# An adaptive linear layer and an int8 feed-forward product: factors of batch 2, first loads, warm-up and last tiles reordered

### What is the reference?

```python
# x (16, 512, 512) f32; w = cond_8 (16, 8); W_base, rhs (512, 512); As (8, 16, 512); Bs (8, 512, 16)
out  = einsum('btc,oc->bto', x, W_base) + b_base
h    = einsum('btc,erc->bter', x, As)
lora = einsum('bter,eor,be->bto', h, Bs, w)
y    = out + lora * 2.0
y_scale = max(|y|, over the row) / 127
f_scale = max(|rhs|, over the column) / 127
acc = int8(round(y / y_scale)) @ int8(round(rhs / f_scale))
return x + acc * y_scale * f_scale
```

### Which lines change?

The factors of batch 2 (`gate_a(2, 0)`, `gated_a_hi(2, 0)`, `gated_a_lo(2, 0)`) are made ahead of the first batch's rows, and not between its tiles. The first two chunks of the weights and the first two tiles of tokens are loaded as pieces of 256 KB. The warm-up has ten matmuls in place of eight, on a 128x128 tile read four times over. The first product chunks, VectorE's maxima of the feed-forward weights and one seed on ScalarE change places. At the end, tile 62's product with the feed-forward weights comes ahead of the transposes of tile 63, and its residual and store come ahead of those of tile 63.

```diff
-        warm = sb("warm", [P, O], bf16)
+        warm = sb("warm", [P, P], bf16)
...
             sp.dma_start(lora_sb[:], lora).then_inc(lora_in, 16)
-            for h in range(2):
-                sp.dma_start(w_base[:, 2 * h:2 * h + 2], ...).then_inc(w_in[h], 16)
-                if h == 0:
-                    load_first_tiles(0)
+            for i in range(2):
+                load_weights(i, i, i + 1)
+                load_first_tiles(i, i, i + 1)
+            load_weights(2, 2, KC)
             sp.dma_start(bias_all[:], bias).then_inc(bias_in, 16)
-            load_first_tiles(1)
+            load_first_tiles(2, 2, NT)
...
# SyncE, end
+            sp.wait_ge(last_out_set, 1)
+            sp.dma_start(last_rows[:, 2], out_sb[:, 1, 2]).then_inc(last_stored[2], 16)
             for h in range(2):
                 cols = slice(h * N // 2, (h + 1) * N // 2)
-                sp.wait_ge(last_out_set, h + 1)
+                sp.wait_ge(last_out_set, h + 2)
                 sp.dma_start(last_rows[:, 3, cols], out_sb[:, 1, 3, cols]).then_inc(last_stored[3 + h], 16)
-            sp.wait_ge(last_out_set, 3)
-            sp.dma_start(last_rows[:, 2], out_sb[:, 1, 2]).then_inc(last_stored[2], 16)
...
# TensorE
-            for ps in (*w_ps, *y_ps, *z_ps):
-                nc.tensor.matmul(ps[:], warm[:, 0:P], warm[:], start=True, stop=True).then_inc(warmed, 1)
+            for ps in (*w_ps, *y_ps, *z_ps, *z_ps):
+                nc.tensor.matmul(ps[:], warm[:], warm[:].unsqueeze(1).to_broadcast([P, O // P, P]),
+                                 start=True, stop=True).then_inc(warmed, 1)
...
             first_product_chunk(0, 0)
             first_product_chunk(0, 1)
             first_product_chunk(1, 0)
-            first_product_chunk(0, 2)
-            first_product_chunk(0, 3)
-            for k in range(1, KC):
-                first_product_chunk(1, k)
+            first_product_chunk(1, 1)
+            for t in range(2):
+                for k in range(2, KC):
+                    first_product_chunk(t, k)
...
             last_int8_product(1, w_ps[0])
-            last_transposes(1, NT - 1)
             pe.wait_ge(last_q_t_set, 1)
             last_int8_product(2, w_ps[1])
+            last_transposes(1, NT - 1)
...
# ScalarE
             weights_hi(0, 0, 0)
+            first_tokens_hi(1)
             weights_hi(1, 0, 1)
-            first_tokens_hi(1)
             gated_a_hi(1, 1)
...
             first_tokens_hi(3)
+            gated_a_hi(2, 0)
...
             weights_hi(NT + 1, 1, 1)
+            first_seed_w(NT + 2, 2)
             seed_y(3, 3)
             integers(0, 0)
-            first_seed_w(NT + 2, 2)
...
             take_ffn_weights()
-            gated_a_hi(2, 0)
...
# VectorE
-            dve.wait_ge(w_in[0], 16)
+            dve.wait_ge(w_in[1], 16)
             seed_w(1, 1)
...
+                gate_a(2, 0)
+                ffn_max(0)
                 rows(0, 0)
-                ffn_max(0)
                 ffn_max(1)
+                ffn_max(2)
                 weights_lo(NT, 1, 0)
                 weights_lo(NT + 1, 1, 1)
-                ffn_max(2)
                 ffn_max(3)
                 ffn_scales()
                 rows(1, 1)
                 weights_lo(NT + 2, 1, 2)
-                gate_a(2, 0)
...
             last_dequantize(z_last[:, 0], w_ps[1], 2, TILES - 1)
+            dve.wait_ge(z_set, TILES - 1)
+            nc.vector.tensor_tensor(out_sb[:, 1, 2], z_last[:, 0], x_res[:, 1, 2], ALU.add).then_inc(last_out_set, 1)
...
-            nc.vector.tensor_tensor(out_sb[:, 1, 2], z_last[:, 0], x_res[:, 1, 2], ALU.add).then_inc(last_out_set, 1)
...
# GpSimd
             tokens_lo(3, 0, 3)
+            gated_a_lo(2, 0)
...
-                        if t == (1 if first and s == 0 else 2) and not last:
+                        if t == 2 and not (last or first and s == 0):
                             gated_a_lo(b + 2, s)
```

More of the change, by code:

```diff
@@ L97, in adaln_ffn_kernel @@
         lora_in, bias_in = sem("lora_in"), sem("bias_in")
-        w_in = [sem(f"w_in{h}") for h in range(2)]
+        w_in = [sem(f"w_in{h}") for h in range(3)]
         f_in = [sem(f"f_in{h}") for h in range(2)]
-        xt_first_in = [sem(f"xt_first_in{h}") for h in range(2)]
+        xt_first_in = [sem(f"xt_first_in{h}") for h in range(3)]
         xt_in = [sem(f"xt_in{i}") for i in range(2)]
@@ L163, in store, with load_first_tiles, load_weights @@
                              ).then_inc(stored[2 * s + half], 16)
-            def load_first_tiles(h):
-                sp.dma_start(xt[:, 0, 2 * h:2 * h + 2], x_t_first[h].rearrange("p (t k c) -> p t k c", t=2, k=KC)
-                             ).then_inc(xt_first_in[h], 16)
+            def load_first_tiles(i, lo, hi):
+                src = x_t_first[lo:hi].rearrange("t p (k c) -> p t k c", k=KC)
+                sp.dma_start(xt[:, 0, lo:hi], src).then_inc(xt_first_in[i], 16)
+            def load_weights(i, lo, hi):
+                sp.dma_start(w_base[:, lo:hi], w_base_t[lo:hi].rearrange("k p o -> p k o")).then_inc(w_in[i], 16)
             sp.dma_start(lora_sb[:], lora).then_inc(lora_in, 16)
-            for h in range(2):
-                sp.dma_start(w_base[:, 2 * h:2 * h + 2], w_base_t[h].rearrange("p (k o) -> p k o", k=2)).then_inc(w_in[h], 16)
-                if h == 0:
-                    load_first_tiles(0)
+            for i in range(2):
+                load_weights(i, i, i + 1)
+                load_first_tiles(i, i, i + 1)
+            load_weights(2, 2, KC)
             sp.dma_start(bias_all[:], bias).then_inc(bias_in, 16)
-            load_first_tiles(1)
+            load_first_tiles(2, 2, NT)
             for h in range(2):
@@ L422, in first_tokens_hi @@
             def first_tokens_hi(t):
-                act.wait_ge(xt_first_in[t // 2], 16)
+                act.wait_ge(xt_first_in[min(t, 2)], 16)
                 nc.scalar.copy(xt_hi[:, 0, t], xt[:, 0, t]).then_inc(xt_hi_set, 1)
@@ L447, in first_seed_w @@
                 act.wait_ge(w_lo_set, f - 3 if f < KC + 2 else f - 1)
+                act.wait_ge(w_in[min(k, 2)], 16)
                 nc.scalar.copy(w_ps[k % 2][:], w_base[:, k]).then_inc(first_w_seed_set, 1)
@@ L561, in weights @@
                 dve.wait_ge(folded, f + 1)
-                dve.wait_ge(w_in[k // 2], 16)
+                dve.wait_ge(w_in[2], 16)
                 ps = w_bank(f, k)
@@ L771 @@
         "x_t_dram": (x_t := x.reshape(b, p, tok // p, p, c // p).transpose(0, 3, 2, 4, 1).reshape(b, p, tok * c // p)),
-        "x_t_first_dram": x_t[0].reshape(p, 2, -1).transpose(1, 0, 2),
+        "x_t_first_dram": x_t[0].reshape(p, tok // p, -1).transpose(1, 0, 2),
         "lora_dram": np.concatenate([
@@ L777 @@
             np.broadcast_to(np.asarray(cond_8).T[:, None, :], (e, r, b)).reshape(e * r, b)], axis=1),
-        "w_base_t_dram": np.asarray(L0_cond_W_base).T.reshape(p, 2, -1).transpose(1, 0, 2),
+        "w_base_t_dram": np.asarray(L0_cond_W_base).T.reshape(p, c // p, o).transpose(1, 0, 2),
         "bias_dram": np.broadcast_to(np.asarray(L0_cond_b_base), (p, o)),
```

### What did one profiled run look like?

The page is one execution under the profiler, slowest core; times in us unless marked ns, Lnnn a source line. Parts: engine busy times, 40 slices in busy tenths (PEclk is TensorE's granted clock), DMA queues, the critical chain, the costliest instruction groups (busy, mean ns, idle before and its releaser), DMA issues.

```text
span 290.9 us, 4546 instructions
## 1 busy us (share of the span) xinstructions
PE 283.1 (97%) x1256; PEld 205.9 (71%) x1256; DVE 205.3 (71%) x411; ACT 193.2 (66%) x346; POOL 180.8 (62%) x149
## 2 busy tenths in 40 slices
PE   7998999999999999999999999999999999999993
PEld 3786677777777777777777777777777777777761
DVE  4687678768578776768777676976767787665455
ACT  3889985766576576667667667666757757665431
POOL 1653586566757657665765866666585665666453
PEclk9999999999999999999999999999999999999998
DMA  7992244948868395675938656593866849436584
GB/s 284 427 409 37 63 155 135 303 159 251 193 215 264 115 308 172 222 209 190 295 113 293 194 189 226 177 311 111 264 210 192 249 128 305 161 109 190 164 287 171
DMA packets 44393, 61.47 MB, mean 211 GB/s; under 512 B 34912, under 2 KB 35168, under 8 KB 40416
## 3 DMA queue, kind: packets, MB, share of 16 engines
q1 hardware_dynamic: 44384, 61.36, 65.0%
HBM read 36.45 MB, written 16.78 MB: 183 GB/s over the span
## 4 chain that ended last, share of the span: by engine, by line
PE 96%; DMA 1%; DVE 1%; issue 1%; SPq 0%; DVEq 0%
PE y_ps L264 20%; PE y_ps L266 20%; PE y_ps L267 20%; PE z_ps L309 18%; PE w_ps L241 5%; PE w_ps L243 5%; PE w_ps L245 5%; DMA w_base<-w_base_t_dram 1%; PE w_ps L390 1%; DVE z_last L680 1%; PE w_ps L338 0%; PE z_ps L321 0%; PE z_ps L328 0%; DVE out_sb L697 0%; PE y_ps L301 0%
## 5 line engine op out<-in xcount | busy, mean ns | idle before, releaser
L709 POOL TENSOR_TENSOR xt_lo<-xt,xt_hi 128x512 fp32r<-128x512 f32 x64 | 82.2, 1286 | 93.5 <-ACT xt_hi L430 85.4
L264 PE MATMUL y_ps<-w_hi,xt_hi 128*128 128x512 f32 x256 | 100.6, 393 | 0.0
L266 PE MATMUL y_ps<-w_lo,xt_hi 128*128 128x512 f32 x256 | 99.8, 390 | 0.0
L267 PE MATMUL y_ps<-w_hi,xt_lo 128*128 128x512 f32 x256 | 99.7, 389 | 0.0
L435 ACT ACTIVATE q<-y_ps,y_inv 128x512 f32<-128x512 f32 x64 | 44.1, 689 | 65.4 <-DVE y_inv L589 65.4
L718 POOL TENSOR_TENSOR out_sb<-z,x_res 128x512 f32<-128x512 f32 x62 | 80.2, 1296 | 8.0 <-DVE z L596 8.0
L583 DVE TENSOR_REDUCE y_max<-y_ps 128x1 f32<-128x512 f32 x64 | 44.3, 692 | 53.2 <-PE y_ps L267 53.0
L309 PE MATMUL z_ps<-f_q,q_t 128*128 128x512 bf16 x244 | 58.0, 380 | 0.0
L264 PEld LDWEIGHTS y_ps<-w_hi,xt_hi 128*128 128x128 f32 x256 | 48.1, 188 | 11.5 <-issue 0.9
L573 DVE TENSOR_TENSOR w_lo<-w_ps,w_hi 128x512 fp32r<-128x512 f32 x62 | 42.5, 688 | 18.2 <-ACT w_hi L420 18.2
L266 PEld LDWEIGHTS y_ps<-w_lo,xt_hi 128*128 128x128 f32 x256 | 48.2, 188 | 10.2
(11 more groups left out here) (70 smaller groups left out, 150.0 us busy)
## 6 DMA issues: line engine op xcount, KB each, us to landing
x_res<-x_in_dram SPq DMA_DIRECT2D x16, 1024.0 KB, 6.2
xt<-x_t_dram SPq DMA_DIRECT2D x15, 1024.0 KB, 5.1
out_dram<-out_sb SPq DMA_DIRECT2D x30, 512.0 KB, 3.2
w_base<-w_base_t_dram SPq DMA_DIRECT2D x2, 512.0 KB, 5.2
xt<-x_t_first_dram SPq DMA_DIRECT2D x2, 512.0 KB, 6.3
f_raw<-ffn_w_dram SPq DMA_DIRECT2D x2, 512.0 KB, 8.3
q_t<-q_int SPq DMA_TRANSPOSE x62, 2.5
out_dram<-out_sb SPq DMA_DIRECT2D x3, 256.0 KB, 2.1
```

The lines of the kernel that those rows point to most:

```text
L264: nc.tensor.matmul(ps[:], hi, w_hi[:, s, k], start=(k == 0 and not seeded), stop=False, skip_group_check=seeded)
L266: nc.tensor.matmul(ps[:], hi, w_lo[:, s, k], start=False, stop=False, skip_group_check=seeded)
L267: return nc.tensor.matmul(ps[:], lo, w_hi[:, s, k], start=False, stop=(k == KC - 1), skip_group_check=seeded)
L709: nc.gpsimd.tensor_tensor(xt_lo[:, s, t], xt[:, s, t], xt_hi[:, s, t].bitcast(fp32), ALU.subtract).then_inc(xt_lo_set, 1)
```

### What were the times without the change?

| what | value |
|---|---|
| median of 3 runs | 293.49 us (293.32 to 293.66) |
| profiled execution, its own time | 292.75 us |
| its span | 290.9 us |
| busy: TensorE, VectorE, ScalarE, GpSimd | 97%, 71%, 66%, 62% |
| chain that ended last | TensorE 96%, DMA 1%, VectorE 1%, issue 1% |
| DMA of `w_base` in that chain, ahead of the first product | 1.26 to 5.30 us |

### Faster or slower?

The edit saved 0.59% of the run time.

| | before | changed |
|---|---|---|
| median of 9 runs each | 293.65 us (293.32 to 294.89) | 292.3 us (292.01 to 292.53) |
| ratio, with 95% interval | | 0.9941 [0.9924, 0.9958] |
| profiled execution, its own time | 292.75 us | 292.31 us |
| span | 290.9 us | 290.6 us |

The change makes the kernel faster by 1.35 us by the medians, and by 1.2 to 2.2 us by the interval. The two profiles differ by only 0.44 us, because the profiled execution of before was one of its shortest: later runs of before, 31 of them, lay between 292.58 and 295.04 us with a median of 293.51 us. The traces of before and after must therefore be compared stretch by stretch, and not by their ends.

What follows compares the result with a forecast made beforehand. The prediction took TensorE to bound the kernel, so only its time lost in the opening and the work behind its last product count. Its terms summed to 293.49 - 1.55, about 291.95 us, range 291.3 to 292.7.

Steps and rivals of the forecast that it cites:

- The factors: Before the first fold of batch 2: making its factors some 12 us earlier removes TensorE's 1.09 us wait; -1.1 us.
- The start: At the first product: an earlier, longer warm-up fills the wait for the weights, with TensorE no longer on low clock; -0.15 us.
- The order of the first chunks: In the opening: tokens and weights sooner fill pauses such as the 0.47 us step at 11.63 us; -0.2 us.
- The end: After the last products: the last store is half as large, but product 63's 0.9 us delay uses VectorE's gain; -0.1 us.

### Why the prediction held in its sum and its main cause, and missed in its smaller terms

The forecast was 291.95 us, a gain of 1.55 us; measured were 292.3 us, a gain of 1.35 us. That the sums lie so close is in part luck: the factors brought more than their 1.1 us, and the other terms, forecast at 0.45 us together, brought nothing that can be measured.

**The main cause** is the one that the prediction named: TensorE no longer pauses for the factors of batch 2. Made alone on the kernel before, this part took 292.01 us against 293.51 us; with all other parts made and this one left out, the kernel took 293.6 us, a ratio to before of 0.9987 [0.9966, 1.0008]. So the factors carry the gain, and the rest comes to nothing that can be measured (between 1.0 us faster and 0.2 us slower, by that interval).

**The factors, forecast -1.1 us, were sized too low.** The 1.09 us is the idle time from the modelled end of the last matmul. TensorE issues every 0.23 us while a matmul is shown for 0.39 us; the matmul before the pause began at 28.01 us, the next would have begun at 28.24 us and began at 29.50 us, which is 1.26 us. The first matmul after the pause also took 0.31 us to the next one, in place of 0.23 us. From the first token chunk to the second fold of batch 2 the traces show 22.61 us before and 21.29 us with the factors alone: 1.32 us.

**The start, forecast -0.15 us, brought nothing, and the cut of the loads made a new wait.** The prediction took the first product, 1.12 us where 0.86 us is usual, to run on TensorE's low clock, from which a longer warm-up would free it. That reading was wrong. In the changed kernel it took 1.10 us although TensorE's pace had already risen ahead of it (its last two warm-up matmuls are 0.30 us apart, where 0.43 us is the low pace); where the low pace did last into it, with only the end put back, it took 1.65 us. So there was next to nothing to win there. The prediction also held that the 256 KB pieces could do no more than leave the start where it was. It looked only at the first product and left out the second fold, which needs chunk 1 of the weights. That chunk was in the first 512 KB, landed at 5.30 us; now it comes behind a piece of tokens and lands at 6.90 us, and TensorE waits 0.73 us for its seed. The first token chunk starts at 9.96 us, against 9.21 us in the trace of before. In exchange the kernel is freed of another wait: the first tokens are there at 6.27 us, where the 512 KB pieces had them at 7.11 us in one execution and at 7.92 us in another, in which TensorE stood for them and started at 10.01 us. With the two weight chunks in one piece again the kernel took 292.18 us, the same within its interval. With the warm-up alone changed it took 293.42 us against 293.51 us. The new wait also has room for a late clock: with only the end put back, the first fold's last matmul started 0.69 us later than in the changed kernel (7.32 against 6.63 us), and the second fold still started at 7.71 us, against 7.76 us.

**The order of the first chunks, forecast -0.2 us, won more and kept nothing.** From the first token chunk to the first fold of batch 1's weights TensorE took 5.44 us, against 5.92 us before, so 0.48 us were won; no run separates the new order from the earlier tokens in this. But the transposes of the feed-forward weights wait for ScalarE's copy of the scales, and there TensorE now shows 0.61 us of idle time. ScalarE reaches that copy 14.69 us after the first token chunk, and 14.64 us before: its work up to there begins with tile 0's quantizing, and in the new order tile 0's product ends behind one more chunk of tile 1. So from the first token chunk to the transposes TensorE takes 15.35 us, against 15.32 us before, and all of the 0.48 us is gone. With that copy ahead of tile 1's quantizing the wait was gone and the stretch 0.56 us shorter; the kernel took 291.99 us.

**The end, forecast -0.1 us, costs about 0.3 us.** The prediction held that tile 63's transposes wait behind product 62, which delays product 63 by 0.9 us and eats the time won on VectorE. The delay came, with 0.79 us, but it was not what ended last: product 63 ended at 286.28 us, and VectorE was busy with the addition for tile 62 until 286.59 us. Left out was that this addition now runs beside GpSimd's: it took 1.35 us in place of 0.68 us and pushed the last dequantizing back. With the old end the span was 290.3 us in place of 290.6 us, and product 63 began at 284.44 in place of 285.23 us; the times (292.05 against 292.3 us) lean the same way without proving it.

What stays open is why the runs of before spread over 2.5 us where those of the changed kernel lie within 0.5 us. The 31 runs of before beside the first kernels lie in three groups: 5 from 292.58 to 292.79 us, 17 from 293.25 to 293.71 us, 9 from 294.49 to 295.04 us. With the factors alone there was one run at 291.33 us, eight from 291.75 to 292.30 us and one at 293.47 us, so each group seems to have moved by 1.4 to 1.5 us, from median to median. The profiled run of before (292.75 us) belongs to the first group and that of the factors alone (292.19 us) to the second, and the first tokens landed 0.81 us later in the latter; that would explain the step between the first two groups. If it does, the first token chunk of a usual run of before starts near 10.0 us, an estimate, and the changed kernel's 9.96 us is no loss against it. The third group was not profiled. It was rarer wherever the warm-up had ten matmuls: 2 of 55 such runs, in six kernels, lay 0.7 us or more above their kernel's median, against 17 of 55 runs of before; but only 10 of the 55 changed the warm-up alone, and with the factors alone, which kept eight matmuls, it was only 1 run of 10.

### What carries over to other kernels?

When one engine is busy for 97% of the span, list its few pauses and take each one's producer out of the queue in which it stands late; a small operation that needs nothing new can be made much earlier, in idle time, for free. Size a pause from start to start, and not by the idle time shown. Before counting a gain in an opening, follow it to the next point where the engine meets a second engine that has no slack: here 0.48 us were won and lost again at the next such point. Cutting a load helps its first half and delays whatever is put between the halves, so look at who reads the second half.

### What did the runs show of the hardware?

VectorE's addition of two tiles in SBUF took 0.68 us with GpSimd idle and 1.35 us in the changed kernel, where it began at 285.24 us while GpSimd's additions, the second of them begun at 284.77 us, ran until 286.04 us:

```profile
283.55 2.49 POOL L724 TENSOR_TENSOR out_sb<-z,x_res 128x512 f32<-128x512 f32 x2 [2.15 <-DVE z L601]
```

It ended 0.55 us after GpSimd did, as if it had done little of its 0.68 us of work before. The Trainium skill, SBUF — State Buffer, section "Who interferes with whom", has it that a VectorE instruction with two SBUF inputs contends with a GpSimd instruction that reads SBUF, and that the one which issues later is blocked until the other is done; this trace agrees.

Smaller pieces did not load faster. Between 2 and 8 us of the span the DMA engines moved 387 GB/s in before and 326 GB/s in the changed kernel, at a busy share of 1.01 and 0.95 (columns: stretch, its length, busy us of each engine, granted clock, DMA share, GB/s):

```profile
2.00:8.00 6.00, 5.68 (x17) 2.65 (x16) 2.77 (x5) 2.12 (x5) 0.19 (x1) 1.00 1.01 387
```

```profile
2.00:8.00 6.00, 5.23 (x15) 2.12 (x14) 2.77 (x5) 2.79 (x6) 1.03 (x1) 1.00 0.95 326
```

The four other kernels with 256 KB pieces among their first loads showed 317 to 328 GB/s there, and the two with none 361 and 387 GB/s. The rows in memory became shorter with the pieces, 2 KB in place of 4 KB a partition, and no run separates the two.

TensorE's warm-up matmuls run 0.43 us apart at first and its later matmuls 0.23 us apart, which for 512 columns is the lower and the higher of its two levels, 1.2 and 2.4 GHz, though the granted clock of these stretches reads 1.00 in the profile throughout. In the changed kernel the pace rose within the warm-up: its last two matmuls, the second of them begun at 4.81 us, are 0.30 us apart.

```profile
4.51 0.68 PE L338 MATMUL z_ps<-warm 128*128 128x512 bf16 x2
```

The first product took 1.10 us there, and 1.65 us in the kernel that had only its end put back, which starts in the same way. There its two matmuls are 0.85 us apart, at 5.37 and 6.22 us, against 0.50 us in the changed kernel:

```profile
5.37 1.65 PE L342 MATMUL w_ps<-w_base,ident 128*128 128x512 f32 x2
```

So the slow pace ended by 4.81 us in one execution and lasted to about 6.2 us in another with the same warm-up, some 1.4 us apart. TensorE: Matmul & The Clock Gate, of the Trainium skill, says in its section "What's actually happening" that the point at which the clock rises varies from run to run by half a microsecond either way. The two executions of this case differ by more than that.
